# A graph network on one core: in the dense slots, TensorE turns the next group's rows ahead of the second product

### What does this kernel compute?

```python
x = _layernorm(x + _L0_gnn_ref(x, src, dst, edge_weight))            # three hops of weighted sums over the edges
x = _layernorm(x + _L1_gnn_ref(x, node_type, edge_type, src, dst, ...))   # typed attention over the edges
x = _layernorm(x + _L2_gnn_ref(x, src, dst))                          # mean over incoming edges
x = _layernorm(x + _L3_gnn_ref(x, edge_index, W1, b1, W2, b2))        # two graph convolutions
...
def gcn_conv(x, W, b, src, dst, n_nodes):      # W1 is 128x256, W2 is 256x128
    ...
    h = x @ W
    out = jax.ops.segment_sum(h[s] * norm, d, num_segments=n_nodes)   # every node has an edge to itself
    return out + b
```

### Which lines change?

TensorE's order of work is changed, nothing else. In `tp` and in the hops, the turn of the next group's rows is issued ahead of the second product of the present group instead of behind it. No instruction is added or taken away.

```diff
                 with pe.Fori(begin, BODIES) as i:
                     for s in range(2):
+                        d_turn(pe, 1 - s)
                         d_second(pe, s)
-                        d_turn(pe, 1 - s)
                         d_first(pe, 1 - s)
...
                             behind = groups_behind(k0, i, s) if dense else 0
+                            if behind:
+                                d_turn(pe, 1 - s)
                             if dense:
                                 d_second(pe, s)
-                            if behind:
-                                d_turn(pe, 1 - s)
                             if nxt is not None:
                                 front(nxt)
                             if behind:
```

### What does the profiler show before the change?

How to read it: one execution, slowest core, us unless ns; L and a number is a source line. 1 busy time by engine, 2 the same in 40 slices (tenths; PEclk the granted TensorE clock), 3 DMA queues, 4 the chain that set the end, 5 groups by cost and what they waited for, 6 DMA issues and landing times. The chain is left out here.

```text
span 5584.7 us, 70078 instructions
## 1 busy us (share of the span) xinstructions
PE 2764.2 (49%) x12793; PEld 1787.2 (32%) x12793; DVE 3626.3 (65%) x13358; ACT 2224.2 (40%) x4741; POOL 3174.6 (57%) x3076
## 2 busy tenths in 40 slices
PE   0000000177787876555537888888722277771111
PEld 0000000044455554333324444444422255551111
DVE  6767655366787886555546887888756577773343
ACT  0000000055565664333325666666555466661111
POOL 5666437555554554777764333433145467766776
PEclk9999999999999998777768898888855599995555
DMA  4565130022466887666644433434345456653332
GB/s 71 100 126 101 9 9 3 19 78 76 136 168 148 161 160 137 121 123 118 120 86 105 106 104 99 106 102 106 71 112 143 126 165 169 171 161 83 87 92 75
DMA packets 944538, 593.81 MB, mean 106 GB/s; under 512 B 195727, under 2 KB 864053, under 8 KB 944424
## 3 DMA queue, kind: packets, MB, share of 16 engines
q1 hardware_dynamic: 624778, 429.98, 26.8%
q0 software_dynamic: 118400, 109.99, 13.3%
q10 hardware_dynamic: 201296, 53.20, 6.2%
HBM read 416.97 MB, written 264.73 MB: 122 GB/s over the span
## 5 line engine op out<-in xcount | busy, mean ns | idle before, releaser
L1559 POOL DMA_INDIRECT b_rows<-node_ext,b_stage x400 | 409.8, 1025 | 641.8 <-POOLq L78 518.0
L1221 POOL DMA_INDIRECT h_rows<-e_rows,h_stage x400 | 408.7, 1022 | 245.4 <-issue 108.4
L344 PE MATMUL ps_dh<-dxT,w1s 128*128 128x512 f32 x784 | 450.5, 704 | 88.7 <-PEq L78 88.6
L353 PE MATMUL ps_do<-w2s,dh 128*128 128x128 f32 x3136 | 406.2, 283 | 0.0
L1237 POOL DMA_INDIRECT node_ext<-h_outr,h_stage_add x200 | 319.6, 1598 | 133.0 <-POOLq L78 81.8
L353 PEld LDWEIGHTS ps_do<-w2s,dh 128*128 128x128 f32 x3136 | 368.7, 193 | 48.0 <-issue 48.0
L331 ACT ACTIVATE dh<-ps_dh,b1s 128x512 f32<-128x512 f32 x392 | 268.2, 686 | 198.1 <-ACTq L78 197.4
L1475 POOL DMA_INDIRECT m_xs<-x_rows,m_stage x200 | 199.1, 995 | 258.8 <-POOLq L78 213.4
L320 ACT ACTIVATE dn<-dx,db,dr 128x128 f32<-128x128 f32 x784 | 322.4, 481 | 22.9 <-ACTq L78 22.3
L545 POOL DMA_INDIRECT rec_src<-rb_moved,rb_stage x200 | 198.4, 992 | 192.9 <-POOLq L78 135.1
L1221 POOL DMA_INDIRECT h_rows<-node_ext,h_stage x200 | 199.4, 997 | 158.7 <-POOLq L78 94.9
(11 more groups left out here) (401 smaller groups left out, 9087.6 us busy)
## 6 DMA issues: line engine op xcount, KB each, us to landing
dx<-in_x SPq DMA_DIRECT2D x196, 256.0 KB
out<-dy SPq DMA_DIRECT2D x196, 256.0 KB, 2.1
node_ext<-in_x ACTq DMA_DIRECT2D x50, 1000.0 KB, 8.4
e_rows<-h_outr SPq DMA_DIRECT2D x100, 256.0 KB
h_keep<-keep_src SPq DMA_DIRECT2D x150, 128.0 KB
h_e1r<-e_rows SPq DMA_DIRECT2D x50, 256.0 KB, 4.5
h_e2r<-e_rows SPq DMA_DIRECT2D x50, 256.0 KB, 5.4
src_x<-b_normal SPq DMA_DIRECT2D x50, 256.0 KB
```

The lines of the kernel that those rows point to most:

```text
L344: nc.tensor.matmul(ps_dh[c][:], w1s[:, c * D:(c + 1) * D], dxT[s][:], start=True, stop=True)\
L353: last = nc.tensor.matmul(ps_do[:, j * P:(j + 1) * P], dh[s][:, c, j * P:(j + 1) * P], w2s[:, c, :], start=False, stop=(j == TG - 1 and c ...
L1221: gp.indirect_dma_start(rows[s][:, j, :], None, table, bass.IndirectOffsetOnAxis(ap=stage[s][:, j:j + 1], axis=0), bounds_check=bound, oob ...
L1559: gp.indirect_dma_start(rows[par][:, k, j, :], None, node_ext[0:N], bass.IndirectOffsetOnAxis(ap=stage[par][:, k, j:j + 1], axis=0), bound ...
```

### What were the times without the change?

| | |
|---|---|
| median of 3 runs | 5580.07 us (5574.4 to 5580.73) |
| the profiled execution | 5586.38 us, span 5584.7 us |
| granted TensorE clock, mean | 0.844 |
| busy: PE, DVE, ACT, POOL | 2764.2, 3626.3, 2224.2, 3174.6 us |
| dense groups on TensorE | from about 1100 to 2891 us |
| one second product (L350 x1, L353 x16) | 0.37 us, then 16 of 0.275 us, overlapped |

### What happened to the run time?

The edit cost 9.8% of the run time.

The changed kernel takes 6124.15 us against 5579.59 us beside it, a ratio of 1.0977 (95% interval 1.0958 to 1.0996): 544.6 us slower. The profiled execution has a span of 6126.3 us.

What follows compares the result with a forecast made beforehand. The prediction took a loop between TensorE and ScalarE, through VectorE in the hops, to bound slots, and GpSimd the third hop. Losses of 83 + 200 + 45, about 328 us, less a little for the clock, gave 5885 us, range 5790 to 5965.

Steps and rivals of the forecast that it cites:

- What bounds a slot: Dense slots: a loop between TensorE and ScalarE, through VectorE in the hops; 8.4 to 8.7 us in table phase, 9.5 in hops.
- The rival that the norm would be ready when the relus end: Copy runs under the second product; each of 150 slots closes 0.9 us sooner, about 5445 us; chance of faster 0.03.
- The norm comes onto the path: Turned first, TensorE must wait for the norm, hidden before, with the second product undone; 2.6 us from relus to turn.
- The terms for the table phase and the first two hops: Table phase: 46 slots lose about 1.8 us each, 83 us; hops: 50 times 2.5 and 50 times 1.5 us, 200 us.
- The term for the third hop: Third hop: GpSimd is the limit and hides most of the delay; 1 us on each of 46 slots, 45 us.
- The clock: TensorE, less busy, may be granted more of its clock; a little taken off the sum of about 328 us.

### Why was the prediction right in direction and wrong in size?

The prediction said slower, 5885 us with a range of 5790 to 5965; the time is 6124 us, and the loss 544.6 us against some 305 forecast. The main cause of the measured outcome is one wait with two costs: TensorE now waits for the next group's norm with the second product still undone (550.6 us of idle time ahead of the turn in the first three dense phases, where the kernel before had 47.4). That lengthens every slot's loop, which is worth some 314 us, and it loses TensorE half its clock for part of each slot, which is worth some 231 us more. The split comes from a run of the changed order in which three discarded products kept TensorE busy during that wait: it took 5882.1 us, 313.8 more than the kernel before measured beside it. The discarded products ended 1.0 to 1.5 us before the turn could start, so they cost the loop nothing; the clock was 1.00 in the table phase and 0.95 in the hops, so the clock's share may be somewhat more than 231 us.

- **What bounds a slot: right.** The loop from the relus through norm, turn, second and first product, and in the hops through VectorE's add and statistics, was foreseen at 8.4 to 8.7 us in the table phase and 9.5 us in the hops. With the clock held by the discarded products the slots were 8.25 us (from one second root to the next) and 9.46 us. The rival that the norm would be ready when the relus end is out: in the changed kernel the norm was done 2.3 us after them.
- **The norm comes onto the path: right, shown.** A norm 0.84 us shorter took 11.5 us off the kernel before and, with the clock held, 139.8 us off the changed order. Holding the second product back until the norm is done, in the old order otherwise, cost 519.9 us by itself.
- **The terms for the table phase and the first two hops: near, but for the clock.** 83 us were forecast for the table phase and 200 for the two hops; with the clock held they lost 64 and 254 us. The second hop was put too low. Its 8.1 us a slot was read from a stretch up to 2200 us, which gives 8.3 and runs 17 us into the third hop; the phase itself takes 384 us before, 7.7 a slot.
- **The term for the third hop: wrong.** 45 us were put on it, 0.2 us were lost. GpSimd is busy 527 us of 724 in both kernels, and with the 0.3 us between its 402 transfers some 648 us are filled; TensorE's delay fits beside it whole.
- **The clock: the step that failed.** The prediction took some 23 us off the sum because a less busy TensorE might be granted more of its clock. The opposite happened, and the rows it was made from pointed that way: 0.94 in the stretch where TensorE was busy 143 of 200 us, 0.75 where it was busy 107. TensorE went from two short waits a slot (0.87 and 1.11 us in the table phase) to one of 3.4 to 4 us. The granted clock fell to 0.50 in it or soon behind it, and the second product took 2.9 to 3.8 us for 2.05, in some slots with the turn slow too, 1.08 us for 0.63. Over the three phases the clock went from 0.98 and 1.00 to 0.77 and 0.80, and this term of some 231 us stood in the sum with the wrong sign.

That the three other terms add up to 328 us, close to the 314 us lost with the clock held, is partly luck: the table phase and the third hop were put 19 and 45 us too high, the first two hops 54 us too low.

The kernel before waits as well, some 203 us in pieces of at most 1.7 us ahead of its two products, and keeps a clock of 0.98 to 1.00. No run kept a longer total of waiting in such pieces, so that the pieces alone save the clock is not shown. By the Trainium skill, "TensorE: Matmul & The Clock Gate", section "HAM oscillation — how this bites in real kernels", a loop that waits between its bursts of matmuls pays for the lost clock in each turn of the loop anew. The traces agree as far as the loss comes back in every slot, and the clock was 1.00 in the table phase once the gap was filled. The length of the wait alone does not set the loss: waits of 2.6 us, with the shorter norm, left a clock of 0.67 over the table phase, and waits of 3.44 us left 0.77.

### What carries over to other kernels?

On an engine that works in order, an instruction that is moved ahead of independent work takes its wait along, and the work behind it pays: move a consumer ahead only if its producer is done by then, here a norm of 1.65 us that had been hidden behind the product. When a change joins TensorE's short waits into one long one, price some of the work behind it at half clock too, and check with a run that fills the gap with discarded matmuls, since it separates the wait from the clock. Before adding up slots, look for the phases that another engine fills: the third hop took the same delay for nothing.

### What was not expected of the hardware?

- A shorter wait did not bring the clock back. With the norm cut by 0.84 us and nothing else, the clock over the table phase fell from 0.77 to 0.67 and ate the gain (507.5 to 502.1 us); the same cut with the gap filled gave 38.1 us. A slot took 10.24 us with either norm, as the mean of two neighbours with the long one and in each with the short one. How the clock falls and rises in such slots depends on how the gaps lie, and no run here settles by what rule.
- The clock did not always fall in the wait. In every second slot of the changed kernel's table phase the turn behind a wait of 3.47 us still took 0.63 us, and only the second product was slow, at 3.02 us.
- Adding work made the kernel quicker: 1170 further instructions on TensorE in 195 slots took some 231 us off.
- In the third hop the clock rose from 0.73 to 0.83 with the fill, and the phase took 719 us instead of 724: the higher clock was worth at most 5 us there, where GpSimd was busy for 526 us.
